# Two recurrent layers of attention and mixture of experts on one core: the expert steps are woven into the attention at other ticks, and the second layer's weights are loaded from SyncE's queue

## The chip, the core and the metric

The kernel runs on one core of a Trainium2 chip. The core has five engines that run their own instruction streams and meet only at semaphores: TensorE (PE, matrix products, with its weight loads shown as PEld), VectorE (DVE), ScalarE (ACT), GpSimd (POOL) and SyncE (SP). SP, ACT and POOL also issue DMAs. The metric is the device time of one execution in microseconds (us); 1166.22 us is the median of three runs before the change (1164.88 to 1173.27).

## What is computed

Eight sequences of 256 tokens with 256 features pass through two layers. Each layer normalises its input, computes an attention s and a gate g from the same normalised rows, and adds s·silu(g). In layer 0 the gate is a mixture of 16 experts of which each token uses four; in layer 1 it is a plain quantised feed-forward.

```python
def reference(...):
    xn = _layernorm(x)
    s = _L0_attn_ref(xn, Wq, Wk, Wv, Wo)        # 32 query heads, 8 key heads, rotary, causal
    g = _silu(_L0_ffn_ref(xn, ...))             # top 4 of 16 experts
    x = x + s * g
    xn = _layernorm(x)
    s = _L1_attn_ref(xn, wq, wk, wv, wo)        # 16 heads, causal
    g = _silu(_L1_ffn_ref(xn, wq_gate, s_gate, wq_up, s_up, wq_down, s_down))
    return x + s * g

def _L0_ffn_ref(x, ...):                        # per expert e
    h = jnp.einsum('mh,eoh->emo', t, w1) + b1[:, None, :]
    a = jnp.minimum(h[..., ::2], LIMIT); b = jnp.clip(h[..., 1::2], -LIMIT, LIMIT)
    y = jnp.einsum('emi,edi->emd', a * jax.nn.sigmoid(ALPHA * a) * (b + 1.0), w2) + b2[:, None, :]
    return x + jnp.einsum('me,emd->md', G, y)

def _qlinear(x, wq, scale):                     # layer 1: integers minus 128, scaled
    return jnp.einsum('bsd,hd->bsh', x, (wq.astype(jnp.float32) - ZERO_POINT) * scale[:, None])
```

## The kernel before

**Passes.** `layer0` handles one sequence per pass. Pass 0 computes the routing: tokens are sorted by expert into 79 blocks of 128 rows. Passes 1 to 6 are one hardware loop (`batches`); each does the attention of a sequence and twelve expert blocks. Pass 7 does the last attention and the seven blocks that are left. Then `layer1` follows behind a barrier of all engines.

**The attention in ticks.** Every engine's program of a pass is a Python generator that yields once per tick, 70 ticks in all. In PE's generator: ticks 0 to 3 turn (transpose) the queries (line 576), tick 4 turns the keys (L583); ticks 5 to 28 make 24 fills of row scores (L596 to L601) into a ring of four PSUM banks, and DVE takes each fill's maximum (L1120); tick 29 turns the maxima (L607), which DVE copies to `nmaxT` (L1125, L1126) and SP sends by eight DMAs into the `shift` rows (L325). Twelve key scores follow (L651 to L662; the first needs the first two of these DMAs), one every two ticks from 30 to 40 and from 46 to 56, with ACT's exponential behind each (L839). The context products stand at ticks 47 and 62, their turns (L632) at 51, 55, 64 and 67. The next sequence's rows are turned at 63 (L545) and projected at 65 (L554); DVE rotates and stacks the result (L1049 to L1069) behind that, and normalises the last context (L1095, L1097) at tick 67 between the two halves of that work. The output product (L693) stands at 69 and needs that normalised context.

**The expert steps.** A block k has four steps, A to D, on every engine:

- A(k): PE's product with the first weights (L721, L723), which DVE cuts into gate and linear part (L1166, L1167); then ACT's tanh (L884).
- C(k): DVE's two products that make the activated rows (L1175, L1179); on PE, C(k) turns the rows of block k+1 (L704), which ACT copies (L874) for A(k+1).
- B(k): PE turns the activated rows of block k (L731); ACT copies the result (L889).
- D(k): PE's second product (L741, L743), which needs that copy; ACT copies the result out (L898) and SP stores it (L346). B(k+1) writes the same PSUM bank and waits for this copy (line 729).

Within a pass the steps come in the fixed order A(k+1), B(k), C(k+1), D(k). `weave` runs one attention tick and then as many expert steps as the table `EXPERTS_AT` names for the tick; the same table serves every engine, so it sets where in each engine's stream a step stands. No engine can pass an instruction that waits.

**The end of layer 0.** In pass 7 the expert steps end at tick 41. POOL then waits until all blocks are stored, gathers eight sets of expert rows for layer 1 (L410) and issues six loads of layer 1's weights behind them (L420). When all have landed, POOL subtracts 128 from one weight matrix (L483) and DVE from the others (L1206). DVE computes the gates of all tokens (L920 to L934, one chain) in tick 66, ahead of the last context's normalisation.

```python
for _ in range(steps.get(tick, 0) if attending else 1):
    beside = beside and next(other, "end") != "end"
```

## Time and profile before

| | before |
|---|---|
| median of three runs | 1166.22 us |
| the profiled execution: its time, its span | 1166.15 us, 1164.3 us |
| one of passes 1 to 6 | 90.1 us |
| PE busy over the span | 984.8 us (85%) |
| DVE busy | 666.6 us (57%) |
| ACT busy | 433.9 us (37%) |
| POOL busy | 226.5 us (19%) |
| layer 1, from its first DVE instruction to the end | 749.5 to 1164.3 us |

The span runs from the first to the last instruction on the core; the execution's time has 1.85 us more around it. An engine's busy share is a mean over stages; what a change is worth is read from the waits of the engine that is full in the stage, here PE, whose idle stretches the timeline gives in brackets with what ended them.

### The profile page before, as it was taken

How to read it: one execution, taken by the hardware profiler on the slowest of the kernel's cores; microseconds unless marked ns; L12 is line 12 of the kernel's file. 1: busy time of each engine (PE TensorE's matmuls, PEld its weight loads, DVE VectorE, ACT ScalarE, POOL GpSimd, SP SyncE). 2: the span in 40 equal slices, each digit the busy share in tenths (PEclk: the TensorE clock that was granted, in tenths of full speed). 3: DMA queues.
4: the chain of work that ended last, by engine and by line, in shares of the span. 5: the costliest groups of instructions: out<-in, count | busy, mean ns of one | idle time of the engine just before them, and what ended most of it. 6: DMA issues, size and time to landing. Idle time of an engine off the chain costs nothing. (4 is left out here: it accounts for less than half of the span.)

```text
span 1164.3 us, 18636 instructions
## 1 busy us (share of the span) xinstructions
PE 984.8 (85%) x5395; PEld 608.3 (52%) x5396; DVE 666.6 (57%) x1676; ACT 433.9 (37%) x854; POOL 226.5 (19%) x405
## 2 busy tenths in 40 slices
PE   1968889889899799799799888179999999999997
PEld 0624544544544554554554553056767666676665
DVE  7666744653652562562572481657767676675862
ACT  2334344344334334335325325023344433444333
POOL 5000321221221221221221214421222122221000
PEclk9986999999999999999999999579999999999999
DMA  8530110110110110110110113311110111101000
GB/s 304 203 147 1 46 48 28 45 38 27 45 47 27 45 42 25 50 39 27 45 42 32 44 30 97 108 36 34 32 40 23 38 32 32 37 23 41 19 10 11
DMA packets 35646, 59.34 MB, mean 51 GB/s; under 512 B 7072, under 2 KB 29728, under 8 KB 35104
## 3 DMA queue, kind: packets, MB, share of 16 engines
q0 software_dynamic: 7584, 21.96, 6.6%
q1 hardware_dynamic: 26400, 23.38, 6.0%
q10 hardware_dynamic: 1632, 13.63, 3.0%
q8 instruction: 15, 0.25, 0.1%
q14 instruction: 15, 0.12, 0.0%
HBM read 41.45 MB, written 16.91 MB: 50 GB/s over the span
## 5 line engine op out<-in xcount | busy, mean ns | idle before, releaser
L1166 DVE TENSOR_SCALAR expert_work<-bank 128x256 f32<-128x256 f32 x79 | 33.5, 424 | 245.1 <-PE bank L723 243.2
L723 PE MATMUL bank<-large,expert_work 128*128 x316 | 148.9, 594 | 0.0
L839 ACT ACTIVATE shared<-ring 128x1024 f32<-128x1024 f32 x96 | 98.0, 1023 | 69.9 <-PE ring L662 46.7
L1120 DVE TENSOR_REDUCE nmax<-ring 128x2 f32<-128x512 f32 (+1 forms) x192 | 119.5, 682 | 4.8 <-PE ring L601 3.5
L367 POOL COPY rows_no<-block_tokens 128x1 uint32 (+1 forms) x79 | 15.2, 192 | 515.0 <-PE bank L704 426.9
L884 ACT ACTIVATE expert_work<-expert_work 128x256 f32<-128x256 f32 x79 | 32.9, 417 | 175.3 <-DVE expert_work L1166 175.3
L1548 PE MATMUL bank<-xnT,large 128*128 128x256 f32 (+1 forms) x384 | 92.9, 381 | 0.0
L371 POOL DMA_INDIRECT rows_in<-normed_rows,rows_no x79 | 80.5, 1019 | 18.8 <-issue 14.4
L743 PE MATMUL bank<-w,expert_work 128*128 x316 | 84.0, 388 | 0.0
L723 PEld LDWEIGHTS bank<-large,expert_work 128*128 128x128 f32 x316 | 57.4, 190 | 43.0 <-issue 39.1
L1548 PEld LDWEIGHTS bank<-xnT,large 128*128 128x128 f32 (+1 forms) x384 | 65.9, 182 | 12.6 <-issue 3.4
L898 ACT ACTIVATE expert_work<-bank 128x256 f32<-128x256 f32 x79 | 30.3, 383 | 112.5 <-PE bank L743 85.9
L1630 ACT ACTIVATE p<-ring 128x512 f32<-128x512 f32 x96 | 54.7, 595 | 35.6 <-PE ring L1498 26.1
L600 PE MATMUL ring<-kT,qT 128*128 128x512 f32 x128 | 67.9, 558 | 0.0
L1660 ACT ACTIVATE htanh<-bank,s_gate 128x256 f32<-128x256 f32 (+1 forms) x48 | 22.7, 473 | 107.8 <-PE bank L1548 107.6
L1781 DVE TENSOR_REDUCE nmax<-ring 128x2 f32<-128x512 f32 (+1 forms) x96 | 60.2, 682 | 2.5 <-PE ring L1455 1.8
L1377 POOL DMA_INDIRECT large<-expert_rows,rows_no x56 | 57.0, 1018 | 9.7 <-issue 3.1
L743 PEld LDWEIGHTS bank<-w,expert_work 128*128 128x128 f32 x316 | 53.7, 190 | 5.9
L741 PE MATMUL bank<-bias,pick 128*128 128x256 bf16 x79 | 21.9, 278 | 33.4 <-ACT expert_work L889 33.4
L1375 POOL TENSOR_TENSOR ready<-ready 128x1 f32<-128x1 f32 x56 | 11.8, 212 | 193.5 <-DVE nmax L1781 52.0
L1560 PE MATMUL bank<-large,hid 128*128 128x256 f32 (+1 forms) x192 | 48.8, 383 | 0.0
L651 PE MATMUL ring<-qT,kT 32*128 32x512 f32 x128 | 33.8, 523 | 16.2 <-ACT shared L839 12.7
(255 smaller groups left out, 2036.3 us busy)
## 6 DMA issues: line engine op xcount, KB each, us to landing
expert_rows<-expert_work SPq DMA_DIRECT2D x79, 128.0 KB, 1.7
large<-in_w ACTq DMA_DIRECT2D x2, 4096.0 KB, 18.6
w<-in_w ACTq DMA_DIRECT2D x2, 2048.0 KB, 10.0
attention_rows<-s_sb SPq DMA_DIRECT2D x9, 256.0 KB, 2.1
large<-attention_rows SPq DMA_DIRECT2D x9, 256.0 KB, 2.8
normed_rows<-w SPq DMA_DIRECT2D x8, 256.0 KB, 17.1
out_x<-dout SPq DMA_DIRECT2D x8, 256.0 KB, 2.2
shift<-nmaxT SPq DMA_DIRECT2D x96, 6.0 KB
```

The costliest lines, as they stand in the source:

```text
L371: nc.gpsimd.indirect_dma_start(rows_in[:, u, :], None, t_rows, bass.IndirectOffsetOnAxis(rows_no[:, u:u + 1], 0)).then_inc(gathered[u], 16)
L600: pe.matmul(o[:], qT[:, hj, P:T], kT[:, hj // 4, 2 * u - 2:2 * u, :], start=True, stop=False)
L651: pe.matmul(o[:], kT[r, h, w, 0:P], qT[r, 4 * h + 2 * u:4 * h + 2 * u + 2, :], start=True, stop=False)
L723: ins = pe.matmul(HB[:], rowsT[:, c * P:(c + 1) * P], w1[:, c, bass.ds(e * 2 * I, 2 * I)], start=False, stop=(c == KC - 1))
L743: ins = pe.matmul(YB[:, 0:D], actT[:, c * P:(c + 1) * P], w2[:, c, bass.ds(e * D, D)], start=False, stop=(c == KC - 1))
L839: act.activation(dst, PAIR[slot].rearrange("p (g n) -> p g n", g=2), ACT.Exp, scale=float(HD0) ** -0.5).then_inc(s["probs"], 1)
L1120: V.tensor_reduce(dst, src, AX.X, ALU.max, negate=True).then_inc(s["row_max"], 1)
L1377: nc.gpsimd.indirect_dma_start(rows[:, c, :], None, y_rows, bass.IndirectOffsetOnAxis(rows_no[:, c:c + 1], 0)).then_inc(s["rows_in1"], 16)
L1548: ins = pe.matmul(HIDDEN[c % 2][0:r, n * T:(n + 1) * T], w[:, k, c * P:c * P + r], xnT[:, k, :], start=(k == 0), stop=(k == KC - 1))
L1560: ins = pe.matmul(DOWN[:, i * D:(i + 1) * D], hid[0:r, d_ % 2, i * P:(i + 1) * P], w_down[0:r, d_, :], start=(d_ == 0 and i == 0), stop=(d ...
L1630: act.activation(dst.rearrange("p j q -> p (j q)"), S[f_ % 2][:], ACT.Exp, scale=float(HD1) ** -0.5).then_inc(s["probs1"], 1)
L1781: V.tensor_reduce(dst, src, AX.X, ALU.max, negate=True).then_inc(s["row_max1"], 1)
```

## The change

The table `EXPERTS_AT` is replaced. The steps keep their order and their content; they stand beside other ticks of the attention, so each engine's stream is interleaved otherwise. The last D of a pass now comes after the last tick. Beside that, the six loads of layer 1's weights are issued by SP instead of POOL, behind the store of the last block, on a semaphore of their own (`layer1_weights`). POOL's eight gathers move from the last expert step to the end of POOL's pass 7, where nothing else stood between.

```diff
-    EXPERTS_AT = {0: 1, 1: 1, 2: 1, 3: 1, 4: 2, 6: 1, 8: 1, 10: 1, 12: 1, 14: 1, 16: 1, 18: 1, 20: 1, 22: 1, 24: 1, 26: 1, 28: 1,
-                  29: 5, 31: 1, 33: 1, 35: 1, 37: 1, 39: 1, 41: 1, 43: 1, 45: 1, 48: 1, 51: 1, 54: 1, 57: 1,
-                  62: 1, 63: 2, 64: 1, 65: 1, 66: 3, 67: 1, 68: 3, 69: 2}
+    EXPERTS_AT = {0: 1, 1: 1, 2: 1, 4: 1, 7: 2, 9: 1, 11: 1, 13: 2, 15: 1, 17: 1, 19: 2, 21: 1, 23: 1, 25: 2,
+                  29: 2, 31: 2, 33: 1, 36: 1, 39: 2, 42: 1, 43: 1, 45: 2, 48: 1, 50: 1, 53: 2, 56: 1, 59: 1,
+                  62: 2, 63: 2, 64: 2, 65: 2, 67: 2, 69: 2}
...
+                    if blocks == BLOCKS - (B - 2) * BPB:
+                        sp.wait_ge(s["y_stored"], 1 + 16 * BLOCKS)
...
+                            sp.dma_start(dst, src).then_inc(s["layer1_weights"], 16)
+                        yield
...
-            def layer1_loads():
+            def layer1_rows():
...
-                    pool.dma_start(dst, src).then_inc(s["layer1_in"], 16)
...
-                    if last:
-                        layer1_loads()
-                        yield
...
-            pool.wait_ge(s["layer1_in"], 16 * (QT * TOPK + 6))
+            layer1_rows()
+            pool.wait_ge(s["layer1_in"], 16 * QT * TOPK)
+            pool.wait_ge(s["layer1_weights"], 16 * 6)
...
-            dve.wait_ge(s["layer1_in"], 16 * (QT * TOPK + 6))
+            dve.wait_ge(s["layer1_weights"], 16 * 6)
```

Three places of the loop show what moves. Line numbers of the changed kernel stand one higher than before for PE and DVE; rows that only load registers or addresses are left out.

PE at the start of a pass, before: the third and the fourth turn of the queries (L576) with C(0) between them, then A(1), the keys' turn (L583), B(0), C(1) and the first row scores.

```order
L576 MATMUL ring<-ident,shared 128x128 x4
L704 MATMUL bank6<-ident,rows_in 128x128 x2
L576 MATMUL ring<-ident,shared 128x128 x4
L721 MATMUL bank5<-bias,pick 128x512
L723 MATMUL bank5<-large,expert_work 128x512
L723 MATMUL bank5<-large,expert_work 128x512
L583 MATMUL bank4<-ident,shared 128x128 x4
L731 MATMUL bank7<-ident,expert_work 128x128 x2
L704 MATMUL bank6<-ident,rows_in 128x128 x2
L596 MATMUL ring<-kT,qT 128x512
L597 MATMUL ring<-row_mask,ident_bf 128x512
```

The same place now:

```order
L577 MATMUL ring<-ident,shared 128x128 x4
L705 MATMUL bank6<-ident,rows_in 128x128 x2
L577 MATMUL ring<-ident,shared 128x128 x4
L584 MATMUL bank4<-ident,shared 128x128 x4
L722 MATMUL bank5<-bias,pick 128x512
L724 MATMUL bank5<-large,expert_work 128x512
L724 MATMUL bank5<-large,expert_work 128x512
L597 MATMUL ring<-kT,qT 128x512
L598 MATMUL ring<-row_mask,ident_bf 128x512
```

The keys' turn stands ahead of A(1), the row scores right behind it, and B(0) with C(1) behind the third fill.

PE at the end of a pass, before: the last context's turn (L632), A(11), B(10), D(10), the output product (L693), B(11) and D(11); of each pair of equal products one is shown.

```order
L632 MATMUL bank4<-ident,ctx_sb 128x128 x4
L721 MATMUL bank5<-bias,pick 128x512
L723 MATMUL bank5<-large,expert_work 128x512
L731 MATMUL bank7<-ident,expert_work 128x128 x2
L741 MATMUL bank7<-bias,pick 128x256
L743 MATMUL bank7<-w2,expert_work 128x256
L693 MATMUL bank4<-w_o,cx 128x256 x4
L731 MATMUL bank7<-ident,expert_work 128x128 x2
L741 MATMUL bank7<-bias,pick 128x256
L743 MATMUL bank7<-w2,expert_work 128x256
```

The same place now:

```order
L722 MATMUL bank5<-bias,pick 128x512
L724 MATMUL bank5<-large,expert_work 128x512
L633 MATMUL bank4<-ident,ctx_sb 128x128 x4
L732 MATMUL bank7<-ident,expert_work 128x128 x2
L694 MATMUL bank4<-w_o,cx 128x256 x4
L742 MATMUL bank7<-bias,pick 128x256
L744 MATMUL bank7<-w2,expert_work 128x256
L732 MATMUL bank7<-ident,expert_work 128x128 x2
L742 MATMUL bank7<-bias,pick 128x256
L744 MATMUL bank7<-w2,expert_work 128x256
```

A(11) has moved ahead of the context's turn and D(10) behind the output product, so that only B(10) is left between that turn and the output product, and nothing between D(10) and B(11).

DVE at the end of a pass, before: the cut of A(10), the stacking of the first half (four rows from L1065), C(10), and the last context's normalisation (L1095, L1097).

```order
L1166 TENSOR_SCALAR expert_work<-bank 128x256
L1167 TENSOR_SCALAR expert_work<-bank 128x256
L1065 CAST shared<-shared 128x32x16
L1066 CAST shared<-shared 128x16x8
L1068 TENSOR_TENSOR shared<-shared 128x16x8
L1069 TENSOR_TENSOR shared<-shared 128x32x16
L1175 SCALAR_TENSOR_TENSOR expert_work<-expert_work 128x256
L1179 SCALAR_TENSOR_TENSOR expert_work<-expert_work 128x256
L1095 RECIPROCAL rec<-bank 128x16
L1097 TENSOR_TENSOR cx<-bank,rec 128x4x4x8
```

The same place now, where the cut is that of A(11):

```order
L1167 TENSOR_SCALAR expert_work<-bank 128x256
L1168 TENSOR_SCALAR expert_work<-bank 128x256
L1066 CAST shared<-shared 128x32x16
L1067 CAST shared<-shared 128x16x8
L1069 TENSOR_TENSOR shared<-shared 128x16x8
L1070 TENSOR_TENSOR shared<-shared 128x32x16
L1096 RECIPROCAL rec<-bank 128x16
L1098 TENSOR_TENSOR cx<-bank,rec 128x4x4x8
```

C(10) has moved ahead of the rotation, and the cut that stands ahead of the stacking belongs to a product which PE makes one block later.

## Rows read from the trace of the kernel before

**Rows 1.** Windows, one pass: length; busy us PE, PEld, DVE, ACT, POOL; PEclk, DMA, GB/s.
```profile
300.61:390.72 90.11, 79.42 (x396) 44.02 (x394) 44.14 (x104) 34.87 (x70) 17.75 (x36) 1.00 0.12 38
```

**Rows 2.** Waits of PE, whole run: who, for whom; us in total, times, longest.
```profile
PE bank L741 <- ACT expert_work L889: 33.4, 37, 1.6
```

**Rows 3.** Timeline of that pass, PE: start us, us, instructions, [idle before <- releaser].
```profile
306.35 0.39 PE L721 MATMUL bank<-bias,pick 128*128 128x512 bf16 x1 [0.81 <-ACT expert_work L874]
...
308.30 0.60 PE L583 MATMUL bank<-ident,shared 128*128 128x128 f32 x4
...
310.76 0.49 PE L596 MATMUL ring<-kT,qT 128*128 128x512 f32 x1 [1.42 <-DVE kT L1108]
...
331.79 0.39 PE L607 MATMUL bank<-ident,nmax 128*32 128x128 f32 x2 [1.27 <-DVE nmax L1120]
...
336.47 0.28 PE L741 MATMUL bank<-bias,pick 128*128 128x256 bf16 x1 [0.80 <-ACT expert_work L889]
...
350.69 0.28 PE L741 MATMUL bank<-bias,pick 128*128 128x256 bf16 x1 [0.95 <-ACT expert_work L889]
...
373.26 0.28 PE L741 MATMUL bank<-bias,pick 128*128 128x256 bf16 x1 [0.42 <-ACT expert_work L889]
...
374.32 2.74 PE L554 MATMUL ring<-w_qkv,xnT 128*128 128x384 f32 x8
...
380.29 0.28 PE L741 MATMUL bank<-bias,pick 128*128 128x256 bf16 x1 [0.86 <-ACT expert_work L889]
...
385.67 0.28 PE L741 MATMUL bank<-bias,pick 128*128 128x256 bf16 x1 [1.57 <-ACT expert_work L889]
...
389.66 0.28 PE L741 MATMUL bank<-bias,pick 128*128 128x256 bf16 x1 [0.83 <-ACT expert_work L889]
```

**Rows 4.** Timeline of that pass, DVE, columns as in rows 3.
```profile
308.50 0.43 DVE L1166 TENSOR_SCALAR expert_work<-bank 128x256 f32<-128x256 f32 x1 [2.14 <-PE bank L723]
...
309.29 1.42 DVE L1108 CAST kT<-bank 32x512 fp32r<-32x512 f32 x2
...
329.25 2.47 DVE L1120 TENSOR_REDUCE nmax<-ring 128x2 f32<-128x512 f32 x4
331.65 0.41 DVE L1175 SCALAR_TENSOR_TENSOR expert_work<-expert_work 128x256 f32<-128x256 f32 x1
...
332.48 0.41 DVE L1125 CAST nmaxT<-bank 32x256 fp32r<-32x256 f32 x1
...
379.09 0.42 DVE L1166 TENSOR_SCALAR expert_work<-bank 128x256 f32<-128x256 f32 x1 [1.67 <-PE bank L723]
...
381.38 0.42 DVE L1175 SCALAR_TENSOR_TENSOR expert_work<-expert_work 128x256 f32<-128x256 f32 x1
```

**Rows 5.** Timeline of that pass, ACT: the copy of D(10)'s result.
```profile
387.01 0.38 ACT L898 ACTIVATE expert_work<-bank 128x256 f32<-128x256 f32 x1 [1.39 <-PE bank L743]
```

**Rows 6.** Timeline of pass 0: copy of the maxima, and the first key score.
```profile
63.69 0.41 DVE L1125 CAST nmaxT<-bank 32x256 fp32r<-32x256 f32 x1 [0.49 <-PE bank L607]
...
67.09 0.79 PE L651 MATMUL ring<-qT,kT 32*128 32x512 f32 x2 [3.43 <-DMA shift<-nmaxT]
```

**Rows 7.** Timeline of pass 7's end, all engines.
```profile
712.72 0.94 POOL L410 DMA_INDIRECT large<-expert_rows,slots  x1 [26.72 <-DMA expert_rows<-expert_work]
...
722.42 0.78 POOL L420 DMA_DIRECT2D large<-in_w_gate  x1
...
734.05 3.86 POOL L483 TENSOR_SCALAR large<-large 128x1408 f32<-128x1408 int32 x1 [7.20 <-DMA large<-in_wo]
734.31 3.22 DVE L933 TENSOR_TENSOR expert_work<-expert_work 128x256 f32<-128x256 f32 x1
...
738.01 0.26 DVE L1095 RECIPROCAL rec<-bank 128x16 f32<-128x16 f32 x1
...
738.65 3.78 PE L693 MATMUL bank<-w_o,cx 128*128 128x256 f32 x8 [10.50 <-DVE cx L1097]
```

**Rows 8.** Windows, five microseconds around that last row, columns as in rows 1.
```profile
735.00:740.00 5.00, 1.34 (x3) 1.17 (x4) 4.90 (x6) 0.00 (x0) 2.91 (x1) 0.50 0.00 0
```

More of the change, by code:

```diff
@@ L190, in layer0 @@
         s = sems(nc, ctx, ["consts_in", "experts_in", "parts", "set", "bias_steps", "gate_steps", "exp_in", "exp_out",
-                           "experts_known", "gathered_even", "gathered_odd", "layer1_in", "blocks_known",
+                           "experts_known", "gathered_even", "gathered_odd", "layer1_in", "layer1_weights", "blocks_known",
                            "cleared", "ones_set", "shaped", "scaled", "vec", "weighted", "t_made", "stored_even", "stored_odd",
@@ L347, in experts @@
                             yield
+                    if blocks == BLOCKS - (B - 2) * BPB:
+                        sp.wait_ge(s["y_stored"], 1 + 16 * BLOCKS)
+                        coming, full = layer1_data(m), HID // P
+                        columns = "(c p) n -> p c n"
+                        for dst, src in ((coming["raw_gate"], a["w_gate"].rearrange(columns, p=P)),
+                                         (coming["raw_up"], a["w_up"].rearrange(columns, p=P)),
+                                         (coming["raw_down"][:, 0:full, :], a["w_down"][0:full * P, :].rearrange(columns, p=P)),
+                                         (coming["raw_down"][0:ROWS[-1], full, :], a["w_down"][full * P:, :]),
+                                         (coming["w_qkv"], a["wqkv1"].rearrange(columns, p=P)),
+                                         (coming["w_o"], a["wo1"].rearrange(columns, p=P))):
+                            sp.dma_start(dst, src).then_inc(s["layer1_weights"], 16)
+                        yield
                 if blocks:
@@ L411, in layer1_loads @@
                                                 bass.IndirectOffsetOnAxis(m["slots"][:, i, k:k + 1], 0)).then_inc(s["layer1_in"], 16)
-                full = HID // P
-                columns = "(c p) n -> p c n"
-                for dst, src in ((coming["raw_gate"], a["w_gate"].rearrange(columns, p=P)),
-                                 (coming["raw_up"], a["w_up"].rearrange(columns, p=P)),
-                                 (coming["raw_down"][:, 0:full, :], a["w_down"][0:full * P, :].rearrange(columns, p=P)),
-                                 (coming["raw_down"][0:ROWS[-1], full, :], a["w_down"][full * P:, :]),
-                                 (coming["w_qkv"], a["wqkv1"].rearrange(columns, p=P)),
-                                 (coming["w_o"], a["wo1"].rearrange(columns, p=P))):
-                    pool.dma_start(dst, src).then_inc(s["layer1_in"], 16)
             coming = layer1_data(m)
```

## The prediction

> **What bounds the kernel now.** I read the windows first. In a pass of the loop PE is busy 79.4 of 90.11 us at a granted clock of 1.00, while DVE is busy 44.1, ACT 34.9 and POOL 17.8 [rows 1]. So PE is the bound, and a change that only moves work can win at most PE's idle time, some 10.5 us a pass; six passes have that length. The waits of PE over the whole run say what the largest part of it is: 37 times PE stood before a second product D because ACT's copy of the turned rows was not there, 33.4 us in all [rows 2]. The timeline of one pass puts these and the other waits in their places [rows 3]. Of eleven waits the reader sees nine that the change touches: 0.81 before A(1), 1.42 before the first row scores, 1.27 before the turn of the maxima, and six before a D (0.80, 0.95, 0.42, 0.86, 1.57, 0.83), which follow a turn B with nothing or only another turn between. Two more, before A(0) and behind the first context product, keep the same neighbours and stay. Layer 1 does the same work as before and only starts at another time.
>
> **Prices.** From starts of neighbouring rows: A takes PE 1.95 (306.35 to 308.30), its cut on DVE starts 2.15 after it (306.35 to 308.50) and takes about 0.75 [rows 3, 4]. D takes 1.06 (389.66 to the pass's end at 390.72) [rows 1, 3]. From 308.30 to 310.76 less 1.42 idle there are eight turns in 1.04, so a B or a C is 0.26 and a turn of four is 0.52 [rows 3]. A row maximum takes DVE 0.60 (four from 329.25 to 331.65), a C on DVE 0.83 (331.65 to 332.48) [rows 4]. A row-score fill takes PE 0.38: from 310.76 to 330.52, where the wait for the last maximum begins, there are 24 fills, three A, three D and six turns of two; 19.76 - 5.85 - 3.18 - 1.56 = 9.17 for the fills [rows 3].
>
> **Start of a pass.** Before, DVE copies the keys (1.42 from 309.29) behind the cut of A(1), and PE waits for that [rows 3, 4]. Now the keys' turn stands ahead of A(1), inside the 0.81 that PE waits there anyway, and DVE copies the keys while PE makes A(1). PE starts the row scores when A(1) ends, at 308.30 in the old pass's time, 2.46 earlier than 310.76, and owes only B(0) and C(1), 0.52, which move into the row stage. PE gains 1.9.
>
> **Row stage.** That gain is not kept, because DVE sets the end here. It starts the maxima behind A(1)'s cut at about 309.25 and has 24 x 0.60, three cuts and four C: 14.4 + 2.25 + 3.3 = 20.0, so without a wait it would end at 329.2 instead of 331.72. But each cut waits for its A, which PE reaches just behind two fills. A(2): 308.30 + seven fills 2.66 + 0.52 + D(0) 1.06 = 312.54, its cut at 314.69; DVE has done seven maxima and C(1) by 314.3 and waits 0.4. The cut ends at 315.45; six maxima and a C take 4.43 to 319.9. A(3): 312.54 + 1.95 + six fills 2.28 + 0.52 + 1.06 = 318.35, cut at 320.5, a wait of 0.6. A(4) likewise at 324.16, cut at 326.3, a wait of 0.6; then 0.75, five maxima and C(4) end at 330.9. The turn of the maxima comes 0.8 earlier. Bounds: nothing, if DVE waits as much more, and 2.5, if it waits for no A. I take 0.8, from the walk.
>
> **Key scores, first half.** The waits before D(4) and D(6) go, 0.80 and 0.95: a key score now stands between each copy and its D, longer than any of these waits. What comes instead: between the turn of the maxima and the first key score only D(3) and A(5) are left, with the turn 1.95 + 1.06 + 0.26 = 3.27 us; before, B(4), C(5) and D(4) stood there too. Pass 0 shows what the `shift` DMAs need when nothing covers them: 3.40 from DVE's copy of the maxima to the first key score, 3.43 of it idle on PE [rows 6]. The copy starts at most 0.69 behind the turn (331.79 to 332.48), and less now that C(4) no longer stands between [rows 3, 4]; with 0.45 the key score can start 3.85 behind the turn, a wait of 0.6. Queued behind it on PE are B(4), C(5) and D(4), nothing that another engine lacks. Net 1.75 - 0.6 = 1.15; bounds 0 (a wait three times as long) and 1.75.
>
> **End of a pass.** Before, four waits: 0.42 + 0.86 + 1.57 + 0.83 = 3.68 [rows 3]. D(9) has the projection and D(10) the output product between copy and D now, so these two go. D(8) has only the turn of the next rows, and ACT evacuates the context product first; I take 0.6, between 0.42 and 0.86. D(11) keeps its 0.83. Two waits are new. First, the output product. PE gets from the projection's end to it by D(9), A(11), a turn of four and B(10): 1.06 + 1.95 + 0.52 + 0.26 = 3.8. DVE has to cut A(11) and stack ahead of the normalisation: A(11)'s cut starts at 1.06 + 2.15 = 3.2, cut and stack take 2.29 (379.09 to 381.38) [rows 4], and from the normalisation's start to the output product it is 0.64 (738.01 to 738.65) [rows 7]; 6.15, a wait of 2.35. Before, A(11), B(10) and D(10) hid this chain. Second, B(11) stands right behind D(10) and needs ACT's copy of D(10)'s result, which starts 1.34 behind D(10) (385.67 to 387.01) and takes 0.38 [rows 3, 5], while D(10) is 1.06: a wait of 0.7. Sum 0.6 + 0.83 + 2.35 + 0.7 = 4.5, a loss of 0.8. DVE's second stacking ends before PE comes to the next pass's turns, so this does not travel. Bounds: from a gain of 1.0 (half the new waits) to a loss of 2.
>
> **A pass, and the ends.** 0.8 + 1.15 - 0.8 = 1.15 a pass, 6.9 over six. Pass 7 gains the same 0.8 in its row stage; its key stage breaks even, since B(6) and D(6) now follow D(5) without cover. Then the weights. Before, POOL issues them behind the gathers at 722.42, and they are there at 734.05; the subtraction that follows takes POOL 3.86, and a DVE product beside it 3.22 [rows 7], where its equals take 0.42, so the gates, and with them the last output product, are 2.8 late. SP can issue the loads as soon as the last block is stored, at 712.7, so even with the gathers beside them they land up to 9.7 earlier. The chain of gates takes most of the ten microseconds before 738.01; the subtraction then falls on its start or ahead of it. Gain between 0 and 2.8; I take 1.1. By the Trainium skill, page "Trainium Kernel Development and Optimization", section Key Constraints, DMAs from SP, ACT and POOL share the same DMA engines and a second issuer saves only issue time; by that the loads gain nothing in transfer, and the end would come to 0.8 instead of 1.1, an estimate. SP has nothing else to issue there, so nothing queues behind the loads.
>
> Sum: 6.9 + 0.8 + 1.1 = 8.8 off the profiled execution's 1166.15, which is 0.07 under the median of the runs: 1157.4.
>
> **The rivals.** *The row stage runs full* (0.22): DVE waits for no A, and each pass wins 2.5 there instead of 0.8. For it: the four-bank ring lets PE run ahead of DVE. Against: each A stands right behind two fills. 6 x 1.7 = 10.2 more, 1147. *The waits only move* (0.20): the row stage gives nothing and the key score waits twice as long; then a pass wins 1.75 - 1.2 - 0.8 = -0.25, and the time stays at 1166. In that case the change does not do what it says. *TensorE's clock falls* (0.08): the wait of 2.35 before the output product is longer than any in the pass now, where the longest is 1.57 and the granted clock 1.00 [rows 1, 3]; in pass 7 PE stood idle 10.5 us before the same product, which then ran at 0.50 and took 3.78 [rows 7, 8], twice its pace. If the fall comes in each pass, the output product (1.9), D(10), B(11) and D(11) (2.4) take twice as long: 4.3 x 6 = 26, so 1183, the side beyond before. It decides from the wait at which the clock falls, which lies between 1.57 and 10.5 here. By the Trainium skill, page "TensorE: Matmul & The Clock Gate", section What's actually happening, the lower level is the default and activity lifts it, so a longer stand before every output product speaks against this change; no row shows it at this length.
>
> **How the numbers follow.** The walk as it stands has 0.45 (1152 to 1162, its own range); the full row stage 0.22, the moved waits 0.20, the clock 0.08, and 0.05 is left for what I do not see. From 1143 to 1175 the first three with their bounds lie inside. One per cent, about what a measurement of this kernel can tell from no change, is 11.7 us. Faster than 1154.5: the second case and a quarter of the first, 0.33. Slower than 1177.9: the clock and what I do not see, 0.13. The rest, 0.54, lies within one per cent.
>
> **What would show it.** In the profile after, a pass should be 89.0 long, with no wait before the row scores, about 2 before the turn of the maxima, a wait on the `shift` DMA before the first key score in every pass, no wait before D(4), D(6), D(9) and D(10), and one of over 2 before the output product that ends with DVE's normalisation. POOL's subtraction should start near 725, with a shorter DVE product beside it. The prediction is wrong if the pass is under 88 or over 90, or if the granted clock of a pass is below 1.00.

## The result and the profile after

| | before | after |
|---|---|---|
| median on the same chips, 20 runs each | 1168.01 us | 1161.36 us |
| ratio, 95% interval | | 0.9943 [0.9929, 0.9957] |
| profiled execution: its time, its span | 1166.15, 1164.3 us | 1163.96, 1162.2 us |
| one of passes 1 to 6 | 90.1 us | 88.8 to 90.3 us |
| pass 7, from its first turn to its output product | 77.66 us | 80.69 us |
| PE busy over the span | 984.8 us (85%) | 1000.1 us (86%) |
| DVE, ACT, POOL busy | 666.6, 433.9, 226.5 us | 661.9, 434.1, 225.1 us |

The change gains 6.65 us in the medians, which is within one per cent; the forecast was a gain of 8.8. The profiled execution is among the slower of the 20 (1157.81 to 1164.66), at a mean granted clock of 0.948 where the 20 lie between 0.948 and 0.960. In it layer 1 is as long as before (425.5 us from the last output product of layer 0 to the end, 425.7 before), so all that differs is in layer 0. Line numbers of PE, DVE and ACT are one higher than before.

The waits of PE over the whole run, columns as in [rows 2]:

```profile
PE bank L694 <- DVE cx L1098: 23.4, 8, 7.4
...
PE bank L608 <- DVE nmax L1121: 17.9, 8, 2.3
...
PE bank L742 <- ACT expert_work L890: 5.7, 13, 0.5
```

The 33.4 us before a second product [rows 2] are down to 5.7. Two other waits have grown: the output product now waits for DVE in every pass, and so, longer than before, does the turn of the maxima. The timeline of pass 3 on PE, columns as in [rows 3]:

```profile
300.29 0.39 PE L722 MATMUL bank<-bias,pick 128*128 128x512 bf16 x1 [0.47 <-ACT expert_work L875]
...
304.33 0.39 PE L722 MATMUL bank<-bias,pick 128*128 128x512 bf16 x1 [0.37 <-ACT expert_work L875]
...
328.72 0.49 PE L608 MATMUL bank<-ident,nmax 128*32 128x128 f32 x2 [2.31 <-DVE nmax L1121]
...
329.22 1.91 PE L744 MATMUL bank<-w,expert_work 128*128 x4
...
331.35 2.35 PE L724 MATMUL bank<-large,expert_work 128*128 x4
333.64 0.50 PE L652 MATMUL ring<-qT,kT 32*128 32x512 f32 x2
...
352.53 0.50 PE L652 MATMUL ring<-qT,kT 32*128 32x512 f32 x2 [1.14 <-ACT shared L840]
...
369.20 0.28 PE L742 MATMUL bank<-bias,pick 128*128 128x256 bf16 x1 [0.40 <-ACT expert_work L890]
...
381.98 2.00 PE L694 MATMUL bank<-w_o,cx 128*128 128x256 f32 x8 [2.40 <-DVE cx L1098]
...
385.59 0.41 PE L732 MATMUL bank<-ident,expert_work 128*128 128x128 f32 x2 [0.65 <-ACT expert_work L899]
386.48 0.28 PE L742 MATMUL bank<-bias,pick 128*128 128x256 bf16 x1 [0.47 <-ACT expert_work L890]
```

All waits of the pass stand in these rows. The waits before D(4), D(6), D(9) and D(10) are gone, as is the one before the row scores. What the timeline does not say by itself is why D(3), directly behind the turn of the maxima, takes 1.91 where its equals take 1.03. The windows of the same pass say it: whole pass, start to the turn of the maxima, from there to the first key score, and from there to the output product (columns as in [rows 1], granted clock third from the right); then the stretch behind the turn alone:

```profile
298.56:387.53 88.97, 80.65 (x395) 44.59 (x394) 43.71 (x104) 34.89 (x70) 18.56 (x36) 0.98 0.12 39
298.56:328.72 30.16, 27.01 (x129) 15.87 (x128) 23.42 (x46) 9.89 (x25) 8.97 (x18) 1.00 0.14 43
328.72:333.64 4.92, 4.92 (x13) 2.70 (x14) 0.61 (x2) 0.38 (x1) 0.00 (x0) 0.65 0.02 5
333.64:381.98 48.34, 44.29 (x236) 22.70 (x235) 16.04 (x47) 23.25 (x41) 9.58 (x18) 1.00 0.11 36
...
328.90:332.30 3.40, 3.40 (x10) 2.19 (x9) 0.61 (x2) 0.38 (x1) 0.00 (x0) 0.50 0.01 4
```

Behind the 2.31 us for which PE stood before the turn of the maxima, the granted clock is at the lower of its two levels (0.50, 1.2 GHz) from 328.9 to 332.3. Such a fall stands behind this turn in passes 1 to 5 and again in pass 7 (from 687.3), and behind the output product in passes 5 (a second one) and 6. The profile of before has 1.00 through passes 1 to 6. The first two of these stretches, in pass 3 of before:

```profile
300.61:331.79 31.18, 27.21 (x130) 15.92 (x128) 23.01 (x45) 10.25 (x25) 7.91 (x18) 1.00 0.14 43
331.79:337.62 5.83, 5.03 (x22) 2.93 (x22) 2.87 (x8) 1.34 (x4) 2.12 (x4) 1.00 0.10 29
```

Then pass 7. Rows of the key scores and the context product, of POOL's subtraction and of the last output product (the first is a window, the others timeline rows):

```profile
711.20:724.90 13.70, 12.59 (x52) 4.75 (x52) 1.10 (x4) 4.81 (x5) 7.31 (x7) 0.50 0.71 248
```

```profile
722.47 3.77 POOL L484 TENSOR_SCALAR large<-large 128x1408 f32<-128x1408 int32 x1 [4.87 <-DMA large<-expert_rows,slots]
...
736.69 3.78 PE L694 MATMUL bank<-w_o,cx 128*128 128x256 f32 x8 [7.39 <-DVE cx L1098]
```

POOL's subtraction stands 12 us earlier than in [rows 7], where DVE has nothing to do, and the gates run without the product of 3.22 us: the wait before the output product is 7.39 instead of 10.50. But from 711.2 to 724.9, 55 us into the pass, the clock is at 0.50, where before it fell 67 us into the pass, when the key scores were done. Pass 7 came to its key score 6 with a lead of 4.8 us and reached the last context's turn 0.8 late.

So two theories stand. **The stands and the clock:** the waits came as walked, but two stands (stretches in which PE waits) of 2.3 and 2.4 us bring the clock down at least once in every pass; and in pass 7 the weights' transfer, now beside the key scores, goes with an early fall. **The rivals:** the low clock costs nothing, because the first key score would wait for its `shift` DMA anyway; and what pass 7 lost is the waits of its own expert steps.

### The profile page after: what moved, and what is told of

Its sections match the earlier page's. It is cut to its first block and busy times, and to the rows that moved or that the text cites. A ratio compares the mean times of both kernels' runs of the same rounds, so it can differ in the third digit from the quotient of the medians.

```text
span 1162.2 us, 18637 instructions
## 1 busy us (share of the span) xinstructions
PE 1000.1 (86%) x5395; PEld 614.6 (53%) x5396; DVE 661.9 (57%) x1676; ACT 434.1 (37%) x854; POOL 225.1 (19%) x399
## 5 line engine op out<-in xcount | busy, mean ns | idle before, releaser
L724 PE MATMUL bank<-large,expert_work 128*128 x316 | 153.3, 608 | 0.0
L744 PE MATMUL bank<-w,expert_work 128*128 x316 | 88.7, 406 | 0.0
L383 POOL DMA_INDIRECT rows_in<-normed_rows,rows_no x79 | 83.9, 1062 | 17.0 <-issue 11.8
L724 PEld LDWEIGHTS bank<-large,expert_work 128*128 128x128 f32 x316 | 60.1, 197 | 48.9 <-issue 41.3
L601 PE MATMUL ring<-kT,qT 128*128 128x512 f32 x128 | 70.9, 588 | 0.0
L744 PEld LDWEIGHTS bank<-w,expert_work 128*128 128x128 f32 x316 | 57.2, 202 | 8.5 <-issue 1.9
L1176 DVE SCALAR_TENSOR_TENSOR expert_work<-expert_work 128x256 f32<-128x256 f32 x79 | 33.3, 421 | 27.0 <-PE bank L732 24.8
```

Source lines behind the costliest of these rows:

```text
L383: nc.gpsimd.indirect_dma_start(rows_in[:, u, :], None, t_rows, bass.IndirectOffsetOnAxis(rows_no[:, u:u + 1], 0)).then_inc(gathered[u], 16)
L601: pe.matmul(o[:], qT[:, hj, P:T], kT[:, hj // 4, 2 * u - 2:2 * u, :], start=True, stop=False)
L724: ins = pe.matmul(HB[:], rowsT[:, c * P:(c + 1) * P], w1[:, c, bass.ds(e * 2 * I, 2 * I)], start=False, stop=(c == KC - 1))
L744: ins = pe.matmul(YB[:, 0:D], actT[:, c * P:(c + 1) * P], w2[:, c, bass.ds(e * D, D)], start=False, stop=(c == KC - 1))
```

## The experiments

A summary first; the ratios are to the runs of before beside them, and "falls" counts the passes among 1 to 6 of the profiled execution in which the granted clock went to 0.50.

| kernel | median us (runs) | ratio [95%] | pass at clock 1.00 | falls | stands over 2 us in a pass |
|---|---|---|---|---|---|
| before | 1168.0 (20) | | 90.1 | 0 | none |
| after | 1161.4 (20) | 0.9943 [0.9929, 0.9957] | none | 6 | maxima, output product |
| e1, table alone | 1160.5 (10) | 0.9933 [0.9906, 0.9960] | 88.1 | 5 | both |
| e2, loads alone | 1168.6 (10) | 1.0016 [0.9990, 1.0043] | 90.1 | 0 | none |
| e3, busy before the maxima | 1159.3 (10) | 0.9929 [0.9898, 0.9960] | 87.8 | 3 | output product |
| e4, A(11) later | 1140.2 (4) | 0.9771 [0.9713, 0.9829] | 85.7 | 3 | maxima |
| e8, e4 and e3 | 1137.9 (4) | 0.9726 [0.9684, 0.9769] | 85.6 | 0 | none |
| e5, row stage moved | 1159.2 (5) | 0.9919 [0.9890, 0.9949] | 87.7 | 4 | output product |
| e6, e5 and e4 | 1138.5 (4) | 0.9746 [0.9708, 0.9784] | 85.6 | 0 | none |
| e7, e6 with POOL's loads | 1139.0 (4) | 0.9748 [0.9696, 0.9800] | 85.6 | 0 | none |
| e9, row stage spaced | 1124.5 (4) | 0.9621 [0.9570, 0.9671] | 83.5 | 0 | none |
| e10, start and key 7 too | 1116.8 (4) | 0.9575 [0.9526, 0.9625] | 82.4 | 0 | none |
| e12, e10 again | 1118.2 (5) | 0.9563 [0.9535, 0.9591] | 82.4 | 0 | none |
| e11, e10 with POOL's loads | 1115.3 (5) | 0.9536 [0.9508, 0.9564] | 82.4 | 0 | none |

**The two halves of the change.** e1 is the kernel before with the new `EXPERTS_AT` and nothing else; e2 the changed kernel with the old table.

> The new table of ticks alone, the second layer's weights issued by POOL as before. First theory (the stands of TensorE lower its clock, in the last pass too): passes 2 to 6 are 88.9 us long as in the changed kernel, with a granted clock of 0.50 for about 3.4 us behind each turn of the maxima; in pass 7 the clock is at 0.50 from the first context product on although no weights move then, so the end gains nothing there: 1165 to 1168, 0 to 3 below before. Second theory (the weights' transfer, now beside the key scores of pass 7, is what goes with the low clock there): the clock of pass 7 stays at 1.00 up to the last context turn, POOL's subtraction again falls on the gates (a DVE product of 3 us there), and the end is the five microseconds ahead that the passes give: 1161 to 1164.

> The table of before, the second layer's weights on SyncE's queue. Passes of 90.1 us with a granted clock of 1.00. First theory: the clock of pass 7 stays at 1.00 up to the last context turn, the gates run without POOL's subtraction beside them, and the last output product comes 2.8 us earlier: 1164 to 1166. Second theory (the weights' transfer goes with the low clock): the clock falls to 0.50 near 712 to 725 in pass 7, the key scores and the context product lose some 5 us, and the end is at 1168 to 1171.

The table alone gives 0.9933, what the whole change gives; the loads alone give nothing that can be measured. In the profiled execution of e1 pass 7 takes 73.61 us to its output product, 4.05 less than before, with the clock at 1.00 to 65 us into the pass; 2.8 of that are lost behind it, where it is 428.5 us to the end instead of 425.7. In that of e2 it takes 79.92, and the clock falls early, beside the weights' transfer (windows, columns as in [rows 1]: two of e2, then the same two of before, whose pass 7 starts 0.4 us earlier):

```profile
712.00:716.00 4.00, 2.80 (x26) 0.83 (x14) 0.00 (x0) 2.31 (x3) 2.76 (x3) 1.00 0.71 227
716.00:720.00 4.00, 4.00 (x20) 1.81 (x16) 0.55 (x2) 2.49 (x3) 2.92 (x4) 0.61 1.06 380
...
712.00:716.00 4.00, 2.80 (x26) 0.94 (x18) 0.00 (x0) 2.20 (x3) 2.67 (x3) 1.00 0.19 55
716.00:720.00 4.00, 4.00 (x28) 2.19 (x26) 0.77 (x3) 3.43 (x4) 3.00 (x4) 1.00 0.38 111
```

PE is as busy as it was there before the change (2.80 and 4.00 us); the table is the old one. So the waits of the expert steps are not what brings the fall of pass 7. One profile each is little; e11 and e12 come back to it.

**The stand before the turn of the maxima**, filled with work that nobody reads:

```diff
+                    if blocks:
+                        for _ in range(8):
+                            pe.matmul(MISC[:], m["ident_bf"][:], m["row_mask"][:].unsqueeze(1).broadcast_to([P, 4, P]),
+                                      start=True, stop=True)
                     pe.wait_ge(s["row_max"], 1 + ROW_FILLS * b + ROW_FILLS)
```

> The changed kernel with eight more bf16 products of 512 columns on TensorE, some 0.22 us each, between the last row score and the wait for the last maximum in passes 1 to 7; their result is read by nobody. First theory (TensorE's stand of 2.3 us there is what lowers its clock): the idle time before the turn of the maxima is 0.5 us, the granted clock stays at 1.00 behind it, D(3) and A(5) take 3.0 us instead of 4.7, a wait of 0.6 us for the shift DMA comes back before the first key score, and a pass is 87.8 us long instead of 88.9: 1155, 6 us below the changed kernel. Rival (the low clock costs nothing, since the first key score would wait for the shift DMA anyway): the pass stays at 88.9 and the time at 1161.

Pass 2, PE (timeline, columns as in [rows 3]), and passes 2 and 3 as windows:

```profile
234.17 1.89 PE L608 MATMUL bank<-row_mask,ident_bf 128*128 128x512 bf16 x8
236.63 0.40 PE L612 MATMUL bank<-ident,nmax 128*32 128x128 f32 x2 [0.57 <-DVE nmax L1125]
...
240.47 0.50 PE L656 MATMUL ring<-qT,kT 32*128 32x512 f32 x2 [0.39 <-DMA shift<-nmaxT]
...
288.74 3.58 PE L698 MATMUL bank<-w_o,cx 128*128 128x256 f32 x8 [2.40 <-DVE cx L1102]
```

```profile
206.52:295.88 89.36, 82.39 (x404) 45.38 (x402) 43.68 (x104) 34.88 (x70) 18.54 (x36) 0.98 0.12 39
295.88:383.69 87.81, 80.86 (x403) 44.23 (x402) 43.67 (x104) 34.88 (x70) 18.55 (x36) 1.00 0.13 39
```

From the turn to the first key score it is 3.84 us instead of 4.92, with a wait of 0.39 for the `shift` DMA: the low clock behind the maxima had cost 1.08, so it was not hidden. But the fall has not gone; it now comes at the other long stand, the output product, in every second pass, where it costs about 1.55 (89.36 against 87.81). The theory holds for the place and the price, and fails in that one filled stand was enough: the median is 2 us below the changed kernel's instead of 6, and the two intervals overlap.

**The stand before the output product.**

```diff
-                  62: 2, 63: 2, 64: 2, 65: 2, 67: 2, 69: 2}
+                  62: 2, 63: 2, 64: 2, 65: 1, 67: 3, 69: 2}
```

> The changed kernel with A(11) behind the last context turn instead of ahead of it (ticks 65 and 67 give 1 and 3 steps instead of 2 and 2). First theory (the 2.4 us before the output product stand there because DVE cuts A(11) ahead of stacking and normalisation): A(11), B(10) and C(11) now cover that chain, the wait before the output product is 0 to 0.4 us, the one before B(11) up to 1 us, and a pass is 86.6 to 87.2 us long: 1148 to 1152. Rival (DVE is the bound at the end of the pass, so the wait only moves to B(11), D(11) and the next pass's first turn): the pass stays above 88.3 and the time above 1158.

PE at the end of pass 3:

```profile
370.54 1.88 PE L724 MATMUL bank<-large,expert_work 128*128 x4
372.26 0.38 PE L732 MATMUL bank<-ident,expert_work 128*128 128x128 f32 x2
372.48 1.89 PE L694 MATMUL bank<-w_o,cx 128*128 128x256 f32 x8
374.67 0.28 PE L742 MATMUL bank<-bias,pick 128*128 128x256 bf16 x1 [0.30 <-ACT expert_work L890]
...
376.54 0.41 PE L732 MATMUL bank<-ident,expert_work 128*128 128x128 f32 x2 [0.65 <-ACT expert_work L899]
```

A(11), cut by DVE behind the normalisation instead of ahead of it, covers the chain whole; the output product waits for nothing, and only D(10) gets a wait of 0.30. The median is 21 us below the changed kernel's, well beyond what was expected. A part of that excess is the clock: the other long stand alone lowers it in three of the six passes only, which take 86.6 to 87.1 us as expected, where the others take 85.7. Another part is pass 7, which reaches its output product after 75.93 us instead of 80.69, since in this profile its clock did not fall early.

**Neither stand left**, by e4 with the products of e3:

> The kernel with A(11) behind the last context turn, and the eight products that nobody reads ahead of the turn of the maxima too, so that neither long stand of TensorE is left in a pass. First theory (the stands bring the falls of the granted clock: two of them in a pass one fall, one of them a fall in some passes, none of them no fall): the clock is 1.00 in passes 1 to 6, each is 85.6 to 85.8 us long, and the time is 3 to 4 us below the 1140.2 of that kernel without the products: 1136 to 1138. Rival (the falls are chance and have nothing to do with the stands): passes of 86.9 us and 0.50 for some 4 us stay in about half of the passes, 1140 or above.

The clock is 1.00 in all six passes, and passes 2 to 6 take 85.6 to 85.8. The median is as expected; e4 was timed on another chip, and the intervals of the two overlap. In the profiled execution (1142.98 us) the clock of pass 7 fell early.

**The row stage.** A(2), A(3) and A(4) further apart, and A(4) directly ahead of the turn of the maxima, in the changed kernel (e5) and together with the move of e4 (e6); lines of the table are joined here:

```diff
-{0: 1, 1: 1, 2: 1, 4: 1, 7: 2, 9: 1, 11: 1, 13: 2, 15: 1, 17: 1, 19: 2, 21: 1, 23: 1, 25: 2, 29: 2, 31: 2, 33: 1, ...
+{0: 1, 1: 1, 2: 1, 4: 1, 7: 2, 9: 1, 12: 1, 14: 2, 17: 1, 20: 1, 22: 2, 24: 1, 28: 1, 29: 5, 31: 1, 33: 1, ...
```

> The changed kernel with the ticks of the row stage alone moved: A(2) at 12, A(3) at 20, and A(4) at 28, directly ahead of the turn of the maxima, with B(3), C(4), D(3), A(5) and B(4) behind that turn. First theory (VectorE ends the row stage late only because its cuts stand for A, and because A(4) with its gate product lies ahead of the last maxima): the stand before the turn of the maxima falls from 2.3 to under 0.3 us, the turn comes 2.7 us earlier in the pass, D(3) waits up to 0.8 us, the first key score waits for no DMA, and a pass is 86.0 to 87.0 us long: 1143 to 1148. Rival (VectorE's work, not its waits, sets the end of the row stage, and the stand goes to D(3) and the first key score instead): the pass stays above 88, the time above 1157.

> The last kernel's row stage, and A(11) behind the last context turn too. First theory: the two gains lie in different stages and add up, and with neither stand left the granted clock is 1.00 through passes 1 to 6: a pass is 83.0 to 83.8 us long, the time 1120 to 1127. Rival (one gain makes the other's wait, as VectorE has less room in a shorter pass): a pass above 84.8, the time above 1134.

The stand before the turn is gone, but the passes are no shorter: 87.7 at clock 1.00 in e5 against 87.8 in e3, 85.6 in e6 against 85.6 in e8. Both first theories failed, and the rivals' times came, though not for their reason. PE's three A in pass 3 of e6, and DVE's cuts of them:

```profile
304.41 0.39 PE L722 MATMUL bank<-bias,pick 128*128 128x512 bf16 x1 [0.45 <-issue]
...
311.60 0.39 PE L722 MATMUL bank<-bias,pick 128*128 128x512 bf16 x1 [0.31 <-issue]
...
318.80 0.39 PE L722 MATMUL bank<-bias,pick 128*128 128x512 bf16 x1 [0.42 <-issue]
...
306.57 0.42 DVE L1167 TENSOR_SCALAR expert_work<-bank 128x256 f32<-128x256 f32 x1 [0.89 <-PE bank L724]
...
313.76 0.42 DVE L1167 TENSOR_SCALAR expert_work<-bank 128x256 f32<-128x256 f32 x1 [0.86 <-PE bank L724]
...
320.96 0.42 DVE L1167 TENSOR_SCALAR expert_work<-bank 128x256 f32<-128x256 f32 x1 [0.87 <-PE bank L724]
```

Each A starts 0.31 to 0.45 late for a wait put down to issue, which the changed kernel does not have, and DVE's cuts wait 2.62 together, where they wait 1.58 in the changed kernel. The A now stands behind row scores of which the last had to wait for DVE's maximum (a full ring), without the D close ahead of it. What the A of a block needs ahead of its first product is the number of its expert, read into a register; that this read is what is late is argued, not shown. e6 still gains on e4 in the clock: no falls.

**The loads in that kernel.** e7 is the kernel before with the table of e6, so POOL issues the loads.

> The same with the second layer's weights issued by POOL again, behind its gathers. First theory (the loads are worth nothing, since the gates and not the weights set the end of pass 7, and POOL's long subtraction falls beside a VectorE product wherever it starts): within 2.5 us of the kernel with SyncE's loads, and rather below it, since the subtraction then starts behind the gates. The prediction's step (loads on SyncE's queue gain 1.1, at most 2.8): 1 to 3 us above that kernel.

1138.5 against 1139.0, with four runs each that spread over 4 and 9.5 us: it decides nothing.

**Spaced for the issue.** The table of e6, its row stage moved:

```diff
-{..., 7: 2, 9: 1, 12: 1, 14: 2, 17: 1, 20: 1, 22: 2, 24: 1, 28: 1, 29: 5, ...
+{..., 8: 2, 10: 1, 12: 1, 16: 2, 18: 1, 20: 1, 24: 2, 26: 1, 28: 1, 29: 5, ...
```

> The kernel with both moves, its row stage spaced anew: B(k) and C(k+1) at ticks 8, 16 and 24, D two ticks behind them, and A(2), A(3), A(4) two ticks behind D, at 12, 20 and 28. In the kernel with both moves each of these A starts 0.3 to 0.45 us late, put down to issue, right behind a row score that had waited for the four-bank ring, and VectorE's cut then waits 0.87 to 0.89. First theory (TensorE's instructions for A are issued late because the row score ahead of A waits for VectorE; a D shortly ahead lets VectorE get on, so that the row scores behind D wait for nothing and A's issue is hidden): no wait put down to issue before A(2) to A(4), the cuts wait under 0.3 us, the turn of the maxima comes 1.5 to 2.2 us earlier in the pass, a pass is 83.4 to 84.2 us long, and the time 8 to 13 us below that kernel: 1126 to 1131. Rival (the row stage is full, its length is the work of VectorE and the distance of the moves does not matter): the pass stays at 85.6, the time at 1138.

```profile
300.25 0.38 PE L722 MATMUL bank<-bias,pick 128*128 128x512 bf16 x1
...
306.79 0.38 PE L722 MATMUL bank<-bias,pick 128*128 128x512 bf16 x1
...
302.39 0.42 DVE L1167 TENSOR_SCALAR expert_work<-bank 128x256 f32<-128x256 f32 x1 [0.16 <-PE bank L724]
...
308.92 0.42 DVE L1167 TENSOR_SCALAR expert_work<-bank 128x256 f32<-128x256 f32 x1 [0.20 <-PE bank L724]
```

The same steps, a few ticks apart: no wait for issue, cuts that wait 0.16 and 0.20, and the third not at all. The turn of the maxima comes 2.0 us earlier in the pass than in e6, the pass is 83.5 and the median 14 us lower, somewhat more than expected. The row stage was not full.

**Two small waits more.** On e9: A(0) and C(0) together at tick 2; D(6) and A(8) at ticks 47 and 48 instead of 48 and 50.

> The same, with A(0) and C(0) both at tick 2 and D(6) and A(8) one and two ticks earlier, so that D(6) stands between the first context product and the key score behind it, which waits 1.14 us in every pass of every kernel so far. First theory (each is a wait of its own, covered by the work moved in front of it): A(0) waits for nothing and A(1) 0.3 us at most, 0.4 us less together; the wait of 1.14 before the key score goes, and the pass is 1.2 to 1.5 us shorter than with the row stage alone. Rival (ScalarE's exponentials pace the key scores behind the first context product, so the wait only moves on to the next one): 0.4 us a pass or less, 2 us in all.

The waits of 0.47 before A(0) and of 1.14 before the key score behind the first context product are gone, the one before A(1) is 0.32 instead of 0.37, and the pass is 1.1 shorter. PE is now busy for 79.5 of 82.4 us:

```profile
284.77:367.17 82.40, 79.53 (x395) 43.45 (x394) 43.81 (x104) 34.55 (x70) 18.70 (x36) 1.00 0.13 42
```

**The loads, on one chip, in this kernel.**

> The last kernel once more, for a comparison on one chip with the next one: its passes are 82.4 us long at a granted clock of 1.00, so that only the last pass is left to differ. First theory (the weights' transfer beside the key scores of pass 7 goes with an early fall of the clock there, which costs 4 to 5 us in a part of the executions, and where it does not fall, POOL's subtraction lands on the gates): 1114 to 1121, and 0.50 either from some 52 us after the start of pass 7 or from some 63 us, where the gates begin.

> The same with the second layer's weights issued by POOL behind its gathers, as in the kernel before. First theory: the granted clock of pass 7 stays at 1.00 until the gates begin, some 63 us after its start, in the profiled execution; POOL's subtraction falls behind the output product; the median is 1 to 4 us below the kernel with SyncE's loads. The prediction's step (the loads on SyncE's queue gain 1.1, between 0 and 2.8): 0 to 3 us above it.

The five runs with POOL's loads (1114.34 to 1116.92) all lie below the five with SyncE's (1117.44 to 1121.42); the medians are 2.85 apart. The passes are equal; the difference is in pass 7, which starts at 617.26 with SyncE's loads and at 616.51 with POOL's. Two windows and the output product (a row of the timeline), SyncE's loads:

```profile
665.00:670.00 5.00, 3.80 (x27) 1.63 (x20) 0.00 (x0) 3.21 (x4) 3.78 (x4) 0.91 0.84 275
670.00:675.00 5.00, 5.00 (x21) 2.58 (x21) 0.71 (x3) 2.82 (x3) 3.78 (x5) 0.50 1.07 348
```

```profile
694.15 3.78 PE L694 MATMUL bank<-w_o,cx 128*128 128x256 f32 x8 [7.79 <-DVE cx L1098]
```

and POOL's:

```profile
665.00:670.00 5.00, 3.80 (x26) 1.73 (x22) 0.55 (x2) 3.99 (x4) 3.78 (x5) 1.00 0.30 82
670.00:675.00 5.00, 3.89 (x30) 1.70 (x32) 0.55 (x2) 3.03 (x3) 4.08 (x5) 1.00 0.40 111
```

```profile
690.55 3.58 PE L693 MATMUL bank<-w_o,cx 128*128 128x256 f32 x8 [10.68 <-DVE cx L1097]
```

With POOL's loads the output product waits longer, since the subtraction falls on a DVE product of the gates again (3.27 us), and still stands 2.85 earlier in the pass (74.04 against 76.89; that the medians differ by the same number is chance). That this is the clock can be read from e10, the same kernel as e12, whose clock did not fall early: there the output product stands at 73.54, and from the start of pass 7 to the end of the span it is 498.1 us, where e11 has 498.5 and e12 502.3. So in these three profiles the early fall costs some 4 us, and SyncE's loads without it cost nothing.

Of the ten profiled executions with SyncE's loads the clock of pass 7 fell 52 to 55 us into the pass in seven and 64 to 66 us in three (e4, e6, e10); of the four with POOL's loads it fell at 64 to 67 in all. So an early fall goes with the transfer beside the key scores, but not always, and that the transfer brings it is not shown. A rival stands untested: the fall may come by chance behind the wait of 1.20 us that PE has in all 14 executions just before the time of the early falls (709.81 in the changed kernel). For the other runs only a mean granted clock is known. It is 0.959 to 0.961 in four of e12's five runs and 0.966 to 0.969 in e11's, which fits; but e12's fifth run, at 0.967, still took 1117.44, and nine of the 25 runs of before beside e1 to e4, with POOL's loads, lie at 0.956 to 0.960 too and took 1169.5 to 1173.9 us, and where the clock fell in those is not on record.

## Why the prediction was right, and where it was not

The time came within the stated range, but one of the prediction's own signs of being wrong came: "if the granted clock of a pass is below 1.00". It is 0.98 in pass 3, each of passes 1 to 6 has a fall, and pass 5, which has two, took 90.27 us.

**The walk of a pass.** It said 89.0; pass 3 is 88.97. The stages show that this is partly luck:

| stage of pass 3 | before | forecast | measured |
|---|---|---|---|
| start to the turn of the maxima | 31.18 | 30.38 | 30.16 |
| turn to the first key score | 5.83 | 4.05 | 4.92 |
| from there to the end | 53.10 | 54.53 | 53.89 |

The forecasts are the prediction's terms put on the lengths of before: 0.8 off the first; off the second the 1.58 of B(4), C(5) and D(4), which move to the third, and D(4)'s wait of 0.80, with 0.6 for the `shift` DMA added; to the third the 1.58 and the loss of 0.8, less D(6)'s 0.95.

- **Row stage: right, and for its reason.** DVE waits 0.44, 0.57 and 0.57 for its cuts (rows below), where 0.4, 0.6 and 0.6 were walked; the turn of the maxima waits 2.31 where "about 2" was said, and comes 1.02 earlier where 0.8 was. The rival of a full row stage (DVE waits for no A) did not come; e9 shows that it was to be had by other ticks, for 2.1 us a pass (85.6 in e6, 83.5 in e9).

```profile
312.71 0.42 DVE L1167 TENSOR_SCALAR expert_work<-bank 128x256 f32<-128x256 f32 x1 [0.44 <-PE bank L724]
...
318.41 0.42 DVE L1167 TENSOR_SCALAR expert_work<-bank 128x256 f32<-128x256 f32 x1 [0.57 <-PE bank L724]
...
324.12 0.42 DVE L1167 TENSOR_SCALAR expert_work<-bank 128x256 f32<-128x256 f32 x1 [0.57 <-PE bank L724]
```

- **Key stage: the step that failed.** D(4) and D(6) wait for nothing, as said. But "a wait of 0.6" for the `shift` DMA before the first key score does not show: the stretch ahead of it, priced at the full clock, runs at the lower one, and D(3) and A(5) take the place of the wait and more. e3 separates the two: 3.84 us with the clock at 1.00 and a wait of 0.39, 4.92 as it is. The term was 1.15 a pass; it came out at 0.28 (1.75 less 1.47).
- **End of the pass: right in kind, 0.56 better in size.** The output product waits 2.40 (2.35 forecast) and B(11) 0.65 (0.7); D(8) waits 0.40 instead of 0.6, D(11) 0.47 instead of 0.83. A loss of 0.24 instead of 0.8. e4 shows that the cause was named rightly: DVE's cut of A(11) ahead of the normalisation.
- **The rival of the clock: its event came, its place and its price did not.** It had a chance of 0.08, put the fall at the output product and 4.3 us on it. The fall stands mostly behind the turn of the maxima and costs 1.08 there, 1.55 at the output product (e3). The price took everything behind the product at half pace; but the clock is back at 1.00 before the first key score, and behind the maxima part of the slow work took the place of a wait (0.39 in e3). In passes 1 to 6 two stands of 2.3 and 2.4 went with a fall in nearly every pass (6 and 5 of 6), one with a fall in about half of them (3, 3 and 4 of 6), and stands of 1.58 and less with none (nine profiled executions, 54 passes). The Trainium skill, page "TensorE: Matmul & The Clock Gate", section What's actually happening, has the lower clock as the default that activity lifts; these counts agree with it. But the length of one stand does not decide: "It decides from the wait at which the clock falls, which lies between 1.57 and 10.5 here" took its upper end from a misread row. In pass 7 of before the clock was at 0.50 already when the stand of 10.50 began, at 728.15 (window below), and in the 8 us before that PE had waited 1.11, 1.15 and 0.77.

```profile
727.80:728.15 0.35, 0.35 (x3) 0.00 (x0) 0.08 (x1) 0.24 (x1) 0.00 (x0) 0.50 1.04 434
```

- **The loads: no gain, and a cost in the last kernel.** The term was a gain of 1.1. With the old table no difference is resolved (e2), nor in the changed kernel (e1) or in e6 (e7); in the last kernel they cost 2.85 on one chip (e12 against e11). What the term left out is the clock: in seven of ten profiles with these loads it fell beside the key scores, and the prediction priced the loads as if they went with nothing else; that they bring the fall is not shown. Its mechanism, the subtraction off the gates, did show in the changed kernel (7.39 instead of 10.50 before the output product), but only beside the early fall: in e4, e6 and e10, where the clock held, the subtraction lay on a product of the gates (2.77 to 2.90 us) and the wait was 10.17 or 10.18; and in e1 and e7 POOL's own loads left it behind the gates, with waits of 7.67 and 7.83. By the Trainium skill, page "Trainium Kernel Development and Optimization", section Key Constraints, a second issuer saves only issue time. The prediction read a gain of nothing from that, and e2 shows no difference either (1.0016 [0.9990, 1.0043]); its "0.8 instead of 1.1" should then have been 0.8 instead of 1.9, for both ends.
- **The sum.** In the profiled execution passes 1 to 6 take 535.40 instead of 540.97, a gain of 5.6 for the 6.9 forecast; the rest is the second fall of pass 5 and the longer pass 6. Pass 7 loses 3.0 instead of gaining 1.9, and pass 1 starts 0.6 later. That is the 2.1 by which its span is shorter. The median's 6.65 lies nearer to the forecast: the profiled execution of before is 1.9 us below its median, and that of after 2.6 above its own, at the lowest clock of the 20.

## What to carry to other kernels

When a change gathers an engine's short waits into fewer long ones, price the long one twice: the time for which TensorE stands, and the slower work behind it. Before a product that waits for a chain of another engine, ask what else that engine does ahead of the chain: moving one block's product behind the last turn was worth some 20 us here, falls of the clock included, three times the change itself. And a step can start late behind a product that waits for a full ring; another step's work two ticks ahead took that away here (e9), though its cause is not shown.

## What the runs showed of the hardware that was not expected

- A stand of TensorE of 2.3 to 2.4 us was followed, in part of the passes, by a stretch at a granted clock of 0.50 (328.9 to 332.3 in pass 3 of the changed kernel). Which of two equal stands got it, and in which pass, changed: with the stand before the maxima filled, it came at the output product in passes 2, 4 and 6 (e3). In pass 7 the clock fell without such a stand: in the 9 us before 711.2 (the changed kernel) PE had waited 0.56, 0.47 and 1.20.
- The first product of an A stood 0.31 to 0.45 us for issue behind a row score that had waited for another engine, and not where a D stood two ticks ahead (e6, e9).
- The granted clock of pass 7 fell some ten microseconds earlier in seven of ten profiled executions in which the weights were loaded beside its key scores, and in none of four in which they were loaded behind POOL's gathers. From the first context product to the last context's turn it took 22.6 to 23.1 us in the seven and 17.1 in the other seven.
